# A graph layer on one core: who stores the tenth column, who turns the sums, and node chunks moved in one DMA of 125 partitions

## The chip, the core and the metric

One NeuronCore of a Trainium2 chip runs the whole program. Its engines are TensorE (PE), VectorE (DVE), ScalarE (ACT), GpSimd (POOL) and SyncE (SP), each with its own list of instructions; they wait for each other on semaphores. SP, ScalarE and GpSimd can issue DMAs, and all of them run on the core's 16 DMA engines. The metric is the device time of one execution in microseconds.

## What is computed

100,000 nodes with 32 features, 25,000 edges with 2 x 32 attributes, sorted by their destination. Cut to what matters:

```
h = relu(layernorm(x))
fs = (h @ W2s + b2s).reshape(n, 2, 32);  fd = (h @ W2d + b2d).reshape(n, 2, 32)
en, ev = fs[src], fd[dst]
e = sum(leaky_relu(en + ev, 0.2) * attn, axis=-1)
ee = exp(e - segment_max(e, dst)[dst])
alpha = ee / max(segment_sum(ee, dst)[dst], 1e-9)
msg = softmax(en * edge_attr * alpha, axis=-1)
g = segment_sum(msg, dst).sum(axis=1)
out = x + (h + g) @ W1 + b1
```

## The kernel before

**Nodes.** All nodes pass in 13 chunks (`CHUNKS`) of 125 partitions (`PN`) with 64 rows of 128 bytes each, the last chunk half as large: x + relu(layernorm(x)) @ W1 + b1 goes to `out`. A chunk is fetched into one of three buffers `xm` and stored from it by `move` (L555), in two DMAs, of 112 (`PA`) and of 13 partitions. SP loads the first three (L578, L582), ScalarE loads the others (`node_load`, L801) and stores all (`node_store`, L797).

**Edges.** The 25,000 edges lie in 196 columns of 128 partitions, a block of 64 columns and one of 132. Column 64 (`SHORT_COL`) has 40 edges only. For each column the rows of x at both ends must be fetched. GpSimd does it with one indirect DMA per column and side (`gather`, L644); but the source rows of the last seven columns come row by row from SP (L602), those of two more columns from ScalarE (L815, `fetch_some`), and the 80 rows of the short column from SP (L594). The edges are worked off in 13 groups `GROUPS`, of 16 columns (the last two of 12 and 8), while the chunks pass beside them.

**Sums.** A softmax over all edges of a node follows for each block (`softmax`), then the third part in 19 groups (`GROUPS3`, eight of 8 columns, eleven of 12): VectorE makes the messages and a running sum over them (the scan at L1538). The sum lies feature by column; `third_turn` (L865) on ScalarE copies it into column by feature (L870) as `run_t`, TensorE transposes it (L1047), ScalarE copies that out of PSUM (`third_rows`, L877), TensorE multiplies by W1 (L1054), and VectorE adds the product to the node's row (L1550, semaphore `s_row`). The eight groups of the first block run beside the edge groups, the eleven of the second at the end, where an extra product for the node on the border of the blocks lies too (`BORDER`).

**Row stores.** The last edge of each node holds the finished row, and it overwrites the row that the node chunk stored. So all row stores wait until every chunk is stored (`s_store`). Columns 0 to 5 are stored by SP, row by row (L616, 768 DMAs), columns 6 to 8 by ScalarE (L901), column 9 (`SHARED_COL`) in part by SP (28 rows, L624) and for the rest by ScalarE (100 rows); columns 10 to 195 by GpSimd with one indirect DMA each (`store_rows`, L711), the short column by SP (40 rows, L633). A row that is not the last of its node is skipped. The offsets of the single rows are prepared on VectorE (`scat_far`), go to DRAM and come back on one partition as `store_idx`, from which an engine loads 32 at a time into registers.

**Order.** Each engine's list is written out by hand. ScalarE's generators `fetched` and `stored` are drawn on between its computing steps by `fetch_some(n)` and `store_some(n)`: before, its stores begin behind the last edge group (`store_some(32)`, L949), then 28, 2 and 8 in each pass of the last loop, in the border pass without the 28. SP's list is: first indices, wait for the weights (`s_w`), chunk 0, indices of block 1, attributes of block 0, chunks 1 and 2, attributes of block 1, the 80 short rows, 896 source rows, 768 stores, 28 stores, 40 stores. GpSimd's list is: gathers of all columns, wait for the node stores, stores of all columns from 10 on, each group behind its `s_row`.

Of the kernel before, what the change touches and what calls it, by code (L numbers as in the profile page):

```python
# [5 lines left out]
def gnn_kernel(nc, x, src, dst, edge_attr, W1, b1, W2s, b2s, W2d, b2d, attn, out):  # L6
# [49 lines left out]
    AT_SHARED = AT_SHORT + SHORT  # L56
    AT_ACT = AT_SHARED + EP
# [65 lines left out]
    PA = 112  # L123
# [23 lines left out]
    with ctx:  # L147
# [420 lines left out]
        def _(sp):  # L568
# [10 lines left out]
            load_indices(sp, 1, dst_idx, dst, s_dst[1])  # L579
# [3 lines left out]
            load_attr(sp, 1, edge_attr, s_attr[1])  # L583
# [21 lines left out]
            sp.wait_ge(s_row, 1 + (POOL0 - 1) // N3[0])  # L605
            sp.wait_ge(s_row_idx, 16)
            for b in range(XB):
                sp.wait_ge(s_store[b], 32 * len(range(b, M, XB)))
            for e0 in range(0, EP * STORED, STORED_AT_ONCE):
                e1 = min(e0 + STORED_AT_ONCE, EP * STORED)  # L610
                _, nodes = nc.values_load_multi_w_load_instructions(
                    store_idx[:, e0:e1], engines=[mybir.EngineType.SP], min_val=0, max_val=(N - 1) * ROW_BYTES,
                    skip_runtime_bounds_check_because="a DMA to NOWHERE is skipped")
                for e, v in enumerate(nodes, e0):
                    p, j = e // STORED, e % STORED
                    sp.dma_start(out_bytes[ds(v, ROW_BYTES)], base[p:p + 1, j, :].bitcast(u8), bounds_check="skip_entire_dma"  # L616
                                 ).then_inc(s_single_scat, 16)
            for e0 in range(AT_SHARED, AT_SHARED + SHARED, STORED_AT_ONCE):
                e1 = min(e0 + STORED_AT_ONCE, AT_SHARED + SHARED)
                _, nodes = nc.values_load_multi_w_load_instructions(  # L620
                    store_idx[:, e0:e1], engines=[mybir.EngineType.SP], min_val=0,
                    max_val=(N - 1) * ROW_BYTES, skip_runtime_bounds_check_because="a DMA to NOWHERE is skipped")
                for p, v in enumerate(nodes, e0 - AT_SHARED):
                    sp.dma_start(out_bytes[ds(v, ROW_BYTES)], base[p:p + 1, SHARED_COL, :].bitcast(u8), bounds_check="skip_entire_dma"  # L624
                                 ).then_inc(s_single_scat, 16)
# [9 lines left out]
            sp.wait_ge(s_single_scat, 16 * (EP * STORED + SHARED + SHORT))  # L635

        @block.gpsimd
        def _(pool):
# [66 lines left out]
            for b in range(XB):  # L705
                pool.wait_ge(s_store[b], 32 * len(range(b, M, XB)))  # L706
# [31 lines left out]
        def _(act):  # L738
            load_indices(act, 0, src_idx, src, s_src[0])
            load_indices(act, 1, src_idx, src, s_src[1])  # L740
# [11 lines left out]
            act.dma_start(attn_all, attn.rearrange("a h f -> a (h f)").to_broadcast([P, HF])).then_inc(s_w, 16)  # L752
            act.wait_ge(s_const, 1)
# [47 lines left out]
            def node_load(m):  # L801
                act.wait_ge(s_store[m % XB], 32 * (m // XB))
                move(act, m, True)

# [60 lines left out]
            def third_turn(t):  # L865
                k, u = block_of(t)
                act.wait_ge(s_run, t + 1)
                if t > 1:
                    act.wait_ge(s_tu, t - 1)
                nc.scalar.activation(run_t[k][u % 2], run_of[k][u % 2].rearrange("p f c -> p c f"), ACT.Copy).then_inc(s_runt, 1)  # L870

# [9 lines left out]
            for at, p1, c, n in ((0, EP, 0, STORED), (AT_SHORT, SHORT, POOL0, 1), (AT_SHARED, EP, SHARED_COL, 1), (AT_ACT, EP, STORED, ASTORED)):  # L881
                act.dma_start(scat_rows[at:at + p1 * n, :].rearrange("(p c) w -> p (c w)", c=n), scat_far[0:p1, c:c + n]
                              ).then_inc(s_scat_dram, 16)


            def rows_stored():
                act.wait_ge(s_row_idx, 16)
                act.wait_ge(s_row, 1 + (POOL0 - 1) // N3[0])
                for b in range(XB):
                    act.wait_ge(s_store[b], 32 * len(range(b, M, XB)))  # L890
                for e0 in range(AT_SHARED + SHARED, STORE_ROWS, ASTORED_AT_ONCE):
                    e1 = min(e0 + ASTORED_AT_ONCE, STORE_ROWS)
                    _, nodes = nc.values_load_multi_w_load_instructions(
                        store_idx[:, e0:e1], engines=[mybir.EngineType.Activation],
                        min_val=0, max_val=(N - 1) * ROW_BYTES, skip_runtime_bounds_check_because="a DMA to NOWHERE is skipped")
                    for e, v in enumerate(nodes, e0):
                        if e < AT_ACT:
                            p, j = e - AT_SHARED, SHARED_COL
                        else:
                            p, j = (e - AT_ACT) // ASTORED, STORED + (e - AT_ACT) % ASTORED  # L900
# [10 lines left out]
            for g, (c0, n) in enumerate(GROUPS):  # L911
                m = MBEFORE + g
                t = third_with(g)
                if m == M:

                    node_store(m - 1)
                act.wait_ge(s_ecent, g + 1)
# [3 lines left out]
                nc.scalar.activation(stde[:, 0:2 * n], vare[:, 0:2 * n], ACT.Sqrt, scale=1.0 / F, bias=eps[0:EP, :]).then_inc(s_estd, 1)  # L921
                if m < M:
# [21 lines left out]
                if m == M - 1:  # L944

                    act.wait_ge(s_scat_dram, 64)
# [9 lines left out]
            for t in range(T0[1], NG3):  # L956
# [14 lines left out]
            act.wait_ge(s_act_scat, 16 * (STORE_ROWS - AT_SHARED - SHARED))  # L971
# [154 lines left out]
        def _(dve):  # L1126
# [160 lines left out]
            def node_norm(m):  # L1287
                n = CHUNKS[m][1] * U
                a, ac, sq = (v[:, 0:n, :] for v in (xm[m % XB], centred(m), sqm))
                dve.wait_ge(s_load[m % XB], 32 * (m // XB + 1))  # L1290
# [191 lines left out]
            def third(t):  # L1482
# [194 lines left out]
```

## Time and profile before

| | us |
|---|---|
| runs shown, median (lowest, highest) | 727.0 (725.47, 730.76) |
| the profiled execution's own time | 730.31 |
| its span, first to last instruction | 728.6 |
| busy in it: GpSimd | 544.4 (75%) |
| busy: VectorE | 490.8 (67%) |
| busy: TensorE matmul / weight load | 305.9 / 251.8 |
| busy: ScalarE | 180.6 (25%) |
| moved by DMA | 42.22 MB in 29167 packets |

The issuing of DMAs is not counted as busy, so SP does not appear among the engines, and ScalarE's share leaves its DMAs out. "SPq" and "ACTq" rows of a timeline show that issuing: the start, the time that the run of DMAs took to issue, and their number. "issue" as the reason of idle time means that the engine waited for nothing that the profile shows.

### The profile page before, as it was taken

How to read it: one execution, taken by the hardware profiler on the slowest of the kernel's cores; microseconds unless marked ns; L12 is line 12 of the kernel's file. 1: busy time of each engine (PE TensorE's matmuls, PEld its weight loads, DVE VectorE, ACT ScalarE, POOL GpSimd, SP SyncE). 2: the span in 40 equal slices, each digit the busy share in tenths (PEclk: the TensorE clock that was granted, in tenths of full speed). 3: DMA queues.
4: the chain of work that ended last, by engine and by line, in shares of the span. 5: the costliest groups of instructions: out<-in, count | busy, mean ns of one | idle time of the engine just before them, and what ended most of it. 6: DMA issues, size and time to landing. Idle time of an engine off the chain costs nothing.

```text
span 728.6 us, 11078 instructions
## 1 busy us (share of the span) xinstructions
PE 305.9 (42%) x1873; PEld 251.8 (35%) x1873; DVE 490.8 (67%) x785; ACT 180.6 (25%) x267; POOL 544.4 (75%) x574
## 2 busy tenths in 40 slices
PE   0056555955663656464628262454011211119200
PEld 0056544734453536353526151343011211119100
DVE  6885479899858786868586665474756675896400
ACT  1222133223214242424242312141111211321100
POOL 6777777777777777777777777777777777777774
PEclk9996768879766969695959695766555555555555
DMA  3996475144114323323131211100000000000000
GB/s 60 289 187 122 121 127 114 28 128 114 27 30 111 71 70 70 72 66 75 19 94 15 70 41 16 14 12 9 9 9 11 13 14 13 13 14 15 12 13 7
DMA packets 29167, 42.22 MB, mean 58 GB/s; under 512 B 16364, under 2 KB 25589, under 8 KB 25840
## 3 DMA queue, kind: packets, MB, share of 16 engines
q10 hardware_dynamic: 6451, 22.84, 10.9%
q0 software_dynamic: 18176, 8.79, 8.5%
q1 hardware_dynamic: 4469, 9.88, 6.3%
q14 instruction: 56, 0.46, 0.2%
q8 instruction: 15, 0.25, 0.2%
HBM read 26.06 MB, written 16.04 MB: 58 GB/s over the span
## 4 chain that ended last, share of the span: by engine, by line
POOL 74%; issue 24%; DMA 0%; POOLq 0%
POOL ends L648 50%; POOL out_dram L711 25%; DMA src_idx<-in_src_dram 0%; POOLq L660 0%; POOLq L734 0%; POOLq L661 0%; POOLq L706 0%; POOLq L700 0%; POOLq L708 0%; POOLq L725 0%
## 5 line engine op out<-in xcount | busy, mean ns | idle before, releaser
L648 POOL DMA_INDIRECT ends<-in_x_dram,dst_idx x195 | 185.6, 952 | 59.5 <-issue 59.5
L711 POOL DMA_INDIRECT out_dram<-ends,scat_idx x185 | 180.2, 974 | 56.4 <-issue 56.4
L648 POOL DMA_INDIRECT ends<-in_x_dram,src_idx x186 | 175.9, 946 | 58.5 <-issue 56.4
L1023 PE MATMUL ps_te<-ident,xce 128*128 128x128 f32 x98 | 27.4, 434 | 154.1 <-DVE xce L1371 138.6
L1002 PE MATMUL ps_om<-w_blocks,htm 128*125 128x128 f32 x400 | 79.1, 326 | 0.0
L1023 PEld LDWEIGHTS ps_te<-ident,xce 128*128 128x128 f32 x98 | 17.5, 217 | 161.3 <-DVE xce L1371 141.0
L1002 PEld LDWEIGHTS ps_om<-w_blocks,htm 128*125 128x125 f32 x400 | 67.3, 212 | 0.0
L1047 PE MATMUL ps_te<-ident,ends 128*128 128x128 f32 x49 | 13.5, 394 | 123.9 <-ACT ends L870 118.9
L1314 DVE TENSOR_TENSOR xm<-ps_om,xm 125x512 f32<-125x512 f32 x50 | 33.3, 686 | 45.2 <-PE ps_om L1002 45.2
L1047 PEld LDWEIGHTS ps_te<-ident,ends 128*128 128x128 f32 x49 | 7.2, 190 | 128.0 <-ACT ends L870 121.4
L989 PE MATMUL ps_tm<-ident,xcm 125*128 125x125 f32 x184 | 31.7, 300 | 42.5 <-DVE xcm L1306 25.2
L777 ACT ACTIVATE htm<-ps_tm 128x500 f32<-128x500 f32 x50 | 29.3, 586 | 74.6 <-PE ps_tm L989 55.0
L1001 PE MATMUL ps_om<-bias_parts,ones 128*125 128x128 bf16 x200 | 47.1, 235 | 0.8 <-ACT htm L777 0.8
L989 PEld LDWEIGHTS ps_tm<-ident,xcm 125*128 125x128 f32 x184 | 23.4, 156 | 46.5 <-issue 25.7
L1089 PE MATMUL ps_s<-w2s_blocks,hte 128*128 128x256 f32 x98 | 39.3, 493 | 0.0
L1089 PE MATMUL ps_s<-w2d_blocks,hte 128*128 128x256 f32 x98 | 37.9, 477 | 0.0
L870 ACT ACTIVATE ends<-ends 128x384 f32<-128x384 f32 (+1 forms) x19 | 14.9, 782 | 91.0 <-issue 80.3
L1550 DVE TENSOR_TENSOR ends<-ps_b,ends 128x384 f32<-128x384 f32 (+1 forms) x19 | 9.4, 496 | 41.2 <-PE ps_b L1054 41.2
L795 ACT ACTIVATE small_s<-ps_s 128x512 f32<-128x512 f32 (+1 forms) x25 | 14.7, 588 | 84.2 <-PE ps_s L1089 84.2
L1361 DVE TENSOR_REDUCE ps_few<-ends 128x32 f32<-128x1024 f32 (+2 forms) x13 | 15.1, 1160 | 28.5 <-DMA ends<-in_x_dram,dst_idx 28.5
L1299 DVE TENSOR_REDUCE varm<-sqm 125x64 f32<-125x2048 f32 (+1 forms) x13 | 28.6, 2201 | 6.7 <-ACT sqm L764 6.7
L1293 DVE TENSOR_REDUCE ps_few<-xm 125x64 f32<-125x2048 f32 (+1 forms) x13 | 28.6, 2203 | 3.4 <-DMA xm<-in_x_dram 3.3
(218 smaller groups left out, 833.2 us busy)
## 6 DMA issues: line engine op xcount, KB each, us to landing
ends<-in_x_dram SPq DMA_DIRECT2D x976, 0.1 KB
out_dram<-ends SPq DMA_DIRECT2D x836, 0.1 KB
out_dram<-xm ACTq DMA_DIRECT2D x12, 896.0 KB
xm<-in_x_dram ACTq DMA_DIRECT2D x9, 896.0 KB
out_dram<-ends ACTq DMA_DIRECT2D x484, 0.1 KB
ends<-in_x_dram ACTq DMA_DIRECT2D x256, 0.1 KB
ends<-in_x_dram,dst_idx POOLq DMA_INDIRECT x195, 2.4
ends<-in_x_dram,src_idx POOLq DMA_INDIRECT x186, 2.4
```

Source lines behind the costliest of these rows:

```text
L648: nc.gpsimd.indirect_dma_start(ends[:, side, j, :], None, x, bass.IndirectOffsetOnAxis(ap=idx[:, j:j + 1], axis=0)).then_inc(done, 16)
L711: nc.gpsimd.indirect_dma_start(out, bass.IndirectOffsetOnAxis(ap=idx, axis=0), of, None, bounds_check=largest, oob_is_err=False).then_inc( ...
L777: nc.scalar.activation(htm[u % 2][:], ps_tm[:, 0:4 * PN], ACT.Relu).then_inc(s_htm, 1)
L989: t = nc.tensor.transpose(ps_tm[:, g * PN:(g + 1) * PN], flat(rows[:, a:a + G, :]), ident[0:PN, 0:PN])
L1001: nc.tensor.matmul(o, ones[:, 0:PN], biased("b1"), start=True, stop=False)
L1002: mm = nc.tensor.matmul(o, htm[u % 2][:, g * PN:(g + 1) * PN], w1_blocks[:], start=False, stop=True)
L1023: t = nc.tensor.transpose(ps_te[:, o * EP:(o + 1) * EP], flat(xce[:, side, c + a * G:c + (a + 1) * G, :]), ident[0:EP, 0:EP])
L1047: mm = nc.tensor.transpose(ps_te[:, a * EP:(a + 1) * EP], flat(run_t[k][u % 2][:, a * G:(a + 1) * G, :]), ident[0:EP, 0:EP])
L1089: mm = nc.tensor.matmul(o, rows_t[a], w[:], start=False, stop=f == len(factors) - 1)
L1293: V.reduce_sum(summ[:, 0:n], a, AX.X).then_inc(s_msum, 1)
L1299: V.reduce_sum(varm[:, 0:n], sq, AX.X).then_inc(s_mvar, 1)
L1314: V.tensor_tensor(o, ps_om[u % 2][0:PN, :], o, ALU.add).then_inc(s_done, 1)
```

## The change

A chunk moves in one DMA of all 125 partitions, and its semaphores count 16 a chunk in place of 32. Column 9 is ScalarE's alone; SP's list of 28 stores goes, and SP waits for the first row group only (it needs columns 0 to 5). `third_turn` goes, and VectorE makes the copy right behind its scan. ScalarE begins its row stores in the last two edge groups. The source indices of block 1 are issued by ScalarE behind the weights; the destination indices and attributes of block 1 are issued by ScalarE, not by SP.

```diff
-    ASTORED = 3
+    ASTORED = 4
     ASTORED_AT_ONCE = 32
-
-    SHARED_COL = STORED + ASTORED
-    SHARED = 28
-    POOL0 = SHARED_COL + 1
+    POOL0 = STORED + ASTORED
...
         def move(engine, m, out_of_x):
             u, n = CHUNKS[m]
-            for p0, p1 in ((0, PA), (PA, PN)):
-                here = xm[m % XB][p0:p1, 0:n * U, :]
-                there = slice(u * U, (u + n) * U)
-                if out_of_x:
-                    engine.dma_start(here, x_n[p0:p1, there, :]).then_inc(s_load[m % XB], 16)
-                else:
-                    engine.dma_start(out_n[p0:p1, there, :], here).then_inc(s_store[m % XB], 16)
+            here = xm[m % XB][:, 0:n * U, :]
+            there = slice(u * U, (u + n) * U)
+            if out_of_x:
+                engine.dma_start(here, x_n[:, there, :]).then_inc(s_load[m % XB], 16)
+            else:
+                engine.dma_start(out_n[:, there, :], here).then_inc(s_store[m % XB], 16)
...
             move(sp, 0, True)
-            load_indices(sp, 1, dst_idx, dst, s_dst[1])
             load_attr(sp, 0, edge_attr, s_attr[0])
             for m in range(1, XB):
                 move(sp, m, True)
-            load_attr(sp, 1, edge_attr, s_attr[1])
...
-            sp.wait_ge(s_row, 1 + (POOL0 - 1) // N3[0])
+            sp.wait_ge(s_row, 1)
...
             load_indices(act, 0, src_idx, src, s_src[0])
-            load_indices(act, 1, src_idx, src, s_src[1])
             load_single(act, src, dst, s_single_idx)
...
             act.dma_start(attn_all, attn.rearrange("a h f -> a (h f)").to_broadcast([P, HF])).then_inc(s_w, 16)
+            load_indices(act, 1, src_idx, src, s_src[1])
             act.wait_ge(s_const, 1)
...
+            load_indices(act, 1, dst_idx, dst, s_dst[1])
+            load_attr(act, 1, edge_attr, s_attr[1])
...
+                if g >= NG - 2:
+                    store_some(8)
                 act.wait_ge(s_ecent, g + 1)
...
                 nc.scalar.activation(stde[:, 0:2 * n], vare[:, 0:2 * n], ACT.Sqrt, scale=1.0 / F, bias=eps[0:EP, :]).then_inc(s_estd, 1)
+                if g >= NG - 2:
+                    store_some(6)
...
+                if g >= NG - 2:
+                    store_some(8)
                 for i in range(len(UNITS[g])):
                     edge_small(g, i)
                 if t is not None:
-                    third_turn(t)
                     third_rows(t)
...
                 else:
-                    store_some(28)
-                third_turn(t)
-                store_some(2)
+                    store_some(30)
                 third_rows(t)
                 if t + 1 < NG3:
                     third_flags(t + 1)
-                    store_some(8)
+                    store_some(10)
                     third_exp(t + 1)
...
                 V.tensor_tensor_scan(flat(now), flat(f_by_c(cont_f[t % 2][:], n)), flat(msg), 0.0, ALU.mult, ALU.add).then_inc(s_run, 1)
+                dve.wait_ge(s_run, t + 1)
+
+                if t > 1:
+                    dve.wait_ge(s_tu, t - 1)
+                V.tensor_copy(run_t[k][u % 2], now.rearrange("p f c -> p c f")).then_inc(s_runt, 1)
                 yield
-                dve.wait_ge(s_run, t + 1)
```

## Rows read from the trace of the kernel before

**Rows 1.** The chain that ended last, by engine and line, shares of the span.

```profile
by line: POOL ends L648 49.5%; POOL out_dram L711 24.9%; issue 24.0%; DMA src_idx<-in_src_dram 0.3%; POOLq L660 0.1%; POOLq L734 0.0%; POOLq L661 0.0%; POOLq L700 0.0%; POOLq L706 0.0%; POOLq L708 0.0%; POOLq L725 0.0%
```

**Rows 2.** POOL's timeline (start, us, engine, line) and the landing of its stores.

```profile
552.03 0.97 POOL L711 DMA_INDIRECT out_dram<-ends,scat_idx  x1 [0.30 <-issue]
...
719.28 0.97 POOL L711 DMA_INDIRECT out_dram<-fix_rows,fix_idx  x1 [0.30 <-issue]
...
DMA to landing us min/median/max: 2.1/2.1/3.2
```

**Rows 3.** SP's timeline: start, us of issuing, line, DMAs.

```profile
80.69 380.03 SPq L602 DMA_DIRECT2D ends<-in_x_dram  x896
463.04 242.23 SPq L616 DMA_DIRECT2D out_dram<-ends  x768
707.21 5.56 SPq L624 DMA_DIRECT2D out_dram<-ends  x28
715.05 12.43 SPq L633 DMA_DIRECT2D out_dram<-ends  x40
```

**Rows 4.** ScalarE's timeline: row stores and one turn.

```profile
527.75 8.06 ACTq L901 DMA_DIRECT2D out_dram<-ends  x28
535.92 0.87 ACT L870 ACTIVATE ends<-ends 128x384 f32<-128x384 f32 x1 [9.56 <-issue]
...
687.01 27.30 ACTq L901 DMA_DIRECT2D out_dram<-ends  x70
```

**Rows 5.** SP's wait at the start; timeline of the start.

```profile
SPq L561 <- DMA hte<-in_L_gnn_attn_dram: 10.3, 1, 10.3
...
0.88 2.25 ACTq L498 DMA_DIRECT2D src_idx<-in_src_dram  x5
...
16.15 1.43 SPq L498 DMA_DIRECT2D dst_idx<-in_dst_dram  x4
...
19.76 1.44 SPq L504 DMA_DIRECT2D er<-in_edge_attr_2x_dram  x4
```

**Rows 6.** SP's fetches, ns min/median/max, in 23:33, 33:56, 212.3:227.3, 227.3:239.8, 117.4:120.2.

```profile
L594 SPq DMA_DIRECT2D ends<-in_x_dram x28: 227/228/299, 23.5 to 32.8; - x28
...
L594 SPq DMA_DIRECT2D ends<-in_x_dram x8: 227/2567/7013, 32.8 to 55.8; - x8
...
L602 SPq DMA_DIRECT2D ends<-in_x_dram x33: 227/228/1150, 212.3 to 227.3; - x33
...
L602 SPq DMA_DIRECT2D ends<-in_x_dram x33: 227/228/273, 227.3 to 239.8; - x33
...
L602 SPq DMA_DIRECT2D ends<-in_x_dram x9: 227/228/228, 117.5 to 120.0; - x9
```

**Rows 7.** Windows: last two columns DMA share and GB/s; start, a load, a store.

```profile
20.00:40.00 20.00, 0.00 (x0) 0.00 (x0) 17.20 (x19) 3.54 (x3) 15.12 (x17) 1.00 1.10 275
...
216.80:221.00 4.20, 0.00 (x0) 0.00 (x0) 4.10 (x8) 1.97 (x2) 3.00 (x4) 0.60 0.89 239
221.90:225.50 3.60, 0.62 (x3) 0.62 (x4) 3.11 (x4) 2.16 (x2) 2.81 (x3) 0.50 0.94 284
```

**Rows 8.** The chunk stores by line, ns of issue; the largest attribute load.

```profile
L563 ACTq DMA_DIRECT2D out_dram<-xm x26: 328/382/544, 56.0 to 435.1; - x26
...
er<-in_edge_attr_2x_dram SPq DMA_DIRECT2D x1, 2640.0 KB
```

**Rows 9.** Turn and scan by line, and VectorE's wait for gathers (L1361).

```profile
L870 ACT ACTIVATE ends<-ends x19: 656/868/875, 239.2 to 685.1; 128x384 f32<-128x384 f32 x11, 128x256 f32<-128x256 f32 x8
...
L1538 DVE TENSOR_TENSOR_SCAN ends<-cont_f,ps_om x11: 952/953/954, 529.7 to 678.8; 128x384 f32<-128x384 f32 x11
...
  DMA ends<-in_x_dram,dst_idx: 28.5, 5
```

**Rows 10.** VectorE's timeline, first group of the second block.

```profile
529.68 0.95 DVE L1538 TENSOR_TENSOR_SCAN ends<-cont_f,ps_om 128x384 f32<-128x384 f32 x1
...
540.01 0.56 DVE L1550 TENSOR_TENSOR ends<-ps_b,ends 128x384 f32<-128x384 f32 x1 [4.60 <-PE ps_b L1054]
```

More of the change, by code:

```diff
@@ L46, in gnn_kernel @@
     ROW_BYTES = 4 * F
-    ASTORED = 3
+    ASTORED = 4
     ASTORED_AT_ONCE = 32
-    SHARED_COL = STORED + ASTORED
-    SHARED = 28
-    POOL0 = SHARED_COL + 1
+    POOL0 = STORED + ASTORED
     AT_SHORT = EP * STORED
-    AT_SHARED = AT_SHORT + SHORT
-    AT_ACT = AT_SHARED + EP
+    AT_ACT = AT_SHORT + SHORT
     STORE_ROWS = AT_ACT + EP * ASTORED
@@ L122, in gnn_kernel @@
     PN = 125
-    PA = 112
     NN = N // PN
@@ L602, in _ @@
                     sp.dma_start(ends[p:p + 1, 0, j, :].bitcast(u8), x_bytes[ds(v, ROW_BYTES)]).then_inc(s_single, 16)
-            sp.wait_ge(s_row, 1 + (POOL0 - 1) // N3[0])
+            sp.wait_ge(s_row, 1)
             sp.wait_ge(s_row_idx, 16)
             for b in range(XB):
-                sp.wait_ge(s_store[b], 32 * len(range(b, M, XB)))
+                sp.wait_ge(s_store[b], 16 * len(range(b, M, XB)))
             for e0 in range(0, EP * STORED, STORED_AT_ONCE):
@@ L616, in _ @@
                     sp.dma_start(out_bytes[ds(v, ROW_BYTES)], base[p:p + 1, j, :].bitcast(u8), bounds_check="skip_entire_dma"
[L617 to L624, printed above, removed]
                                  ).then_inc(s_single_scat, 16)
@@ L634, in _ @@
                                  ).then_inc(s_single_scat, 16)
-            sp.wait_ge(s_single_scat, 16 * (EP * STORED + SHARED + SHORT))
+            sp.wait_ge(s_single_scat, 16 * (EP * STORED + SHORT))
         @block.gpsimd
@@ L705, in _ @@
             for b in range(XB):
-                pool.wait_ge(s_store[b], 32 * len(range(b, M, XB)))
+                pool.wait_ge(s_store[b], 16 * len(range(b, M, XB)))
             largest = pool.to_reg(N - 1)
@@ L801, in node_load @@
             def node_load(m):
-                act.wait_ge(s_store[m % XB], 32 * (m // XB))
+                act.wait_ge(s_store[m % XB], 16 * (m // XB))
                 move(act, m, True)
+            load_indices(act, 1, dst_idx, dst, s_dst[1])
+            load_attr(act, 1, edge_attr, s_attr[1])
             def rows_fetched():
@@ L863, in third_exp @@
                 nc.scalar.activation(z[k], z[k], ACT.Exp).then_inc(s_ez, 1)
[L865 to L870, printed above, removed]
             def third_rows(t):
@@ L880, in _ @@
             act.wait_ge(s_scat_far, 2)
-            for at, p1, c, n in ((0, EP, 0, STORED), (AT_SHORT, SHORT, POOL0, 1), (AT_SHARED, EP, SHARED_COL, 1), (AT_ACT, EP, STORED, ASTORED)):
+            for at, p1, c, n in ((0, EP, 0, STORED), (AT_SHORT, SHORT, POOL0, 1), (AT_ACT, EP, STORED, ASTORED)):
                 act.dma_start(scat_rows[at:at + p1 * n, :].rearrange("(p c) w -> p (c w)", c=n), scat_far[0:p1, c:c + n]
@@ L889, in rows_stored @@
                 for b in range(XB):
-                    act.wait_ge(s_store[b], 32 * len(range(b, M, XB)))
-                for e0 in range(AT_SHARED + SHARED, STORE_ROWS, ASTORED_AT_ONCE):
+                    act.wait_ge(s_store[b], 16 * len(range(b, M, XB)))
+                for e0 in range(AT_ACT, STORE_ROWS, ASTORED_AT_ONCE):
                     e1 = min(e0 + ASTORED_AT_ONCE, STORE_ROWS)
@@ L896, in rows_stored @@
                     for e, v in enumerate(nodes, e0):
[L897 to L900, printed above, removed]
+                        p, j = (e - AT_ACT) // ASTORED, STORED + (e - AT_ACT) % ASTORED
                         act.dma_start(out_bytes[ds(v, ROW_BYTES)], base[p:p + 1, j, :].bitcast(u8), bounds_check="skip_entire_dma"
@@ L944, in _ @@
                 if m == M - 1:
-                    act.wait_ge(s_scat_dram, 64)
+                    act.wait_ge(s_scat_dram, 48)
                     act.dma_start(store_idx, scat_rows.rearrange("(a p) w -> a (p w)", a=1)).then_inc(s_row_idx, 16)
@@ L970, in _ @@
                 pass
-            act.wait_ge(s_act_scat, 16 * (STORE_ROWS - AT_SHARED - SHARED))
+            act.wait_ge(s_act_scat, 16 * (STORE_ROWS - (AT_ACT)))
         @block.tensor
@@ L1289, in node_norm @@
                 a, ac, sq = (v[:, 0:n, :] for v in (xm[m % XB], centred(m), sqm))
-                dve.wait_ge(s_load[m % XB], 32 * (m // XB + 1))
+                dve.wait_ge(s_load[m % XB], 16 * (m // XB + 1))
                 if m:
```

## The prediction, made before the changed kernel ran

> **What bounds the kernel now.** I read the page first, then the chain that ended last, then the timelines of SP and POOL, then the windows.
>
> The page shows GpSimd (POOL) busy 75% of the span and VectorE 67%, and its chain is POOL and its own "issue" time throughout, with 0.3% for a DMA at the start [rows 1]: it never waits for another engine. It issues 568 indirect DMAs at 1.25 us (gathers) and 1.28 us (stores). Its last one starts at 719.28 and ends at 720.25 [rows 2]; landing takes 2.1 us from the start, at most 3.2 [rows 2], so POOL's work is done at 721.4 to 722.5.
>
> That is 6 to 7 us before the end of the span, 728.6. SP fills the difference. Its timeline has no gap worth the name from 80.69 us on: 896 row fetches in 380.03 us, 768 row stores in 242.23, 28 stores in 5.56, 40 stores in 12.43, with 1.9 to 2.3 us between two lists in which it loads registers [rows 3]. It ends at 715.05 + 12.43 = 727.48, and 1.1 us later the span is over. So there are two nearly equal bounds, **SP at 727.5 and POOL at 720.3** before their landings. ScalarE's last 70 row stores start at 687.01 and take 27.30: 714.3 [rows 4].
>
> All numbers below are of the profiled execution, 730.31 us with a span of 728.6 (1.7 us outside it). The median of the runs is 727.0, 3.3 us lower; I carry differences over unchanged.
>
> **The change, part by part.**
>
> *The tenth column.* SP loses its 28 stores and the register load before them: from 707.21, where they start, to 715.05, where the next list starts [rows 3], 7.84 us. SP would end at 727.48 - 7.84 = 719.6, the span at 720.8 by SP and at about 722 by POOL. ScalarE gets 28 more, some 8.1 us at the rate of its row "x28, 8.06" [rows 4]. But 22 stores move into each of the last two edge groups, 44 in all, and its loop runs 40 per pass in place of 38, less 2 in the border pass. Before the last list it has issued 414 now, about 456 after; 56 remain instead of 70, so it ends near 714.3 - 14 x 0.39 = 709. Not a bound. SP's weaker wait (the first row group instead of the second) frees nothing: both were done 200 us earlier.
>
> *SP's start.* SP waits 10.3 us for the weights until 15.35 [rows 5]. Four source-index DMAs no longer precede them on ScalarE's queue (five take 2.25 us, so 1.8 us earlier). SP also drops four index DMAs (1.43), the four DMAs of the second attribute block (1.44 [rows 5]) and one of each pair of moves (three, at 0.38 each as the chunk stores [rows 8], 1.1): 4.1 us. Together 5.9 us. I take none of it as gain, because right behind, between 33 and 56 us, SP is held up: 8 row fetches have a median of 2567 ns, where 28 before them had 228 [rows 6]. The DMA engines are full then, share 1.10 [rows 7], with 9.3 MB of chunks and attributes (three chunks of 1.0, attributes of 2.0 and 4.2, of which the largest DMA is 2.6 [rows 8]). The change puts 4.2 MB of that on ScalarE's queue but moves no fewer bytes. Bounds: 5.9 us gained, and 10 us lost if the rows in SP's queue get through later behind the longer-lasting chunk DMAs. I take 2 us lost.
>
> *A node chunk in one DMA.* 26 moves become 26 DMAs instead of 52. Each DMA of ScalarE costs it 0.38 us of issue [rows 8], so 20 + 26 halves to 23, 9 us saved on an engine that is no bound: nothing. What matters is how long the chunk stands in the way of SP's rows. Now a load has a DMA share of 0.89 over 4.2 us, 239 GB/s, and a store 0.94 over 3.6 us, 284 GB/s: nearly all 16 engines work [rows 7]. SP pays for the store: the 33 fetches (one register load among them) from 212.3 to 227.3 take 15.0 us with a store in them, the next 33, 227.3 to 239.8, take 12.5 [rows 6]. That is 2.5 us a store, in single issues of up to 1150 ns against 228 [rows 6]. A load alone costs nothing: the nine fetches from 117.4 to 120.2, behind one, have at most 228 ns [rows 6]. No row shows a 125-row DMA. Bounds per store: 0 (if the new one loads the engines less and lets SP through) and 7.5 us (if it lasts three times as long and holds SP for as long). With some 10 stores in SP's fetching (13, 26 DMAs [rows 8], less two in the crowded start and the last, half as large), that is 25 us gained to 50 us lost. The value I take is the nearest row's, 2.5 us as now, plus 1 us in all for longer queues.
>
> Two sentences of the Trainium skill pull in opposite directions here. "DMA: Bandwidth & Descriptors", "Why a DMA increments its semaphore by 16 and not by 1", says that a DMA from SP or ScalarE runs on the largest number of engines up to 16 that divides its row count, which is 16 for 112 rows and 5 for 125; the trace agrees for 112 (share 0.89 to 0.94). Its "Rules for kernel authors" call two DMAs over disjoint partitions pointless and want one. By the first rule the time would be the slower rival's below, by the second the forecast's.
>
> *The turns on VectorE.* 19 copies leave ScalarE (656 to 875 ns [rows 9]) and come to VectorE between the scan and the closing product. Nearest rows there: 0.56 us for 128x384 elements of an elementwise operation [rows 10], 0.95 for the 384-element scan [rows 9]. I take 0.6: 11 us in all. VectorE is idle 28.5 us for gathers [rows 9] and 4.6 before a row add such as the one at 540 [rows 10], so this lies beside other work. Behind the copy TensorE's transposes come earlier, since ScalarE's turn of the first group of the second block waited from 530.6 (end of the scan) to 535.92 behind 28 row stores [rows 4, 10]. But the next ScalarE step still stands behind 30 of them, so the row add comes out about where it is. POOL's cover: the row of the first group of the second block is added by 540.57, and POOL wants it at 552.03 [rows 10, 2], 11.5 us of slack. The new stores in the last two edge groups (22 a group, about 7 us of issue and one register load of 2.3) lie mostly in ScalarE's waits; no more than the 18 us that they take in both groups could be added, nothing at best. I take 4 us, inside the slack. If that cover is gone, each further us is a us of the end. The copies could also slow POOL, by at most as long as they last, 11 us, or not at all; its store beside VectorE's work lasts 0.97 us as does the last one, beside none [rows 2]: I take 0.
>
> **Sum.** SP: 727.48 - 7.84 + 2 + 1 = 722.6, with landing 1.1 more 723.7. POOL: 722. The later is SP, a span of 723.7, 4.9 us less than 728.6; 727.0 - 4.9 = **722 us**. The most that can be had is POOL's end, 6.6 us or 0.9%: not 1%, which is about what a measurement here can tell from no change.
>
> **The rivals.**
>
> *Slower: the chunk no longer spreads, and its stores hold SP three times as long.* If 125 rows go over 5 of 16 engines at the rate per engine of now, a chunk takes 239/(16 x 0.89) x 5 = 84 GB/s, 12 us for a load, and by 284 GB/s and 0.94, 94 GB/s, 11 us for a store. The stall of 2.5 us in 3.6 us of store becomes up to 7.5; I take 3 to 5 us more for 10 stores, 30 to 50 us. SP ends at 749.6 to 769.6, the time is 749 to 769, centre 758. For it: SP's fetches all follow each other with no wait to absorb a loss, and its start is held by full DMA engines already [rows 6, 7]. Against it: a store on fewer engines moves less at a time, and it is the store at 284 GB/s, not the load at 239, that holds SP. It decides as soon as all shifts of SP together exceed 7.8 us past its own 719.6. Chance 0.37.
>
> *Level: SP gains nothing, or the gain is lost again by a few us*, by a startup later by up to 10 us or one to three us more per store: 725 to 734. Chance 0.14, a part of it above 1% slower.
>
> *POOL must wait for its rows.* VectorE and ScalarE fall 12 us or more behind in the last edge groups and the second softmax, and POOL stands at 552. Price: one us for each past 11.5; with 16 us late 4.5 us, 726. For it: the 44 stores. Against: the waits they fall into. Chance 0.04.
>
> *Better than the sum:* the store stall goes, SP ends far before POOL, the time is POOL's: 720.4. Within the forecast's chance, 0.45, whose own range is 719 to 725.
>
> **Numbers.** Likeliest 722. Range 718 to 757: the lower end is POOL's end less the scatter of the runs, the upper end takes in about half of the slower rival's cases and leaves 0.18 above it. Faster by over 1% (below 719.7) 0.08, from scatter at POOL's bound; within 1% 0.50; slower by over 1% 0.42, the slower rival and a part of the level one.
>
> **What would show it.** Right: SP's timeline without the list of 28 and ending at 720 to 725; POOL's last operation still at 719 to 720; 33 fetches with a store in them in about 15 us. The slower rival: chunk windows with a DMA share near 0.3 for 10 us, SP's fetches ending at 490 to 510 and not at 460.7. The third rival: a wait of POOL for a VectorE row near 552. The forecast is wrong if SP's fetches end more than 7.8 us later than now.

## The result, and the profile of the changed kernel

The changed kernel takes 751.3 us (median of 4 runs, 743.6 to 754.5) where the kernel before takes 727.2 in the same comparison: 1.0329 times as long, 95% interval 1.028 to 1.0377. The forecast was 722 and lay on the wrong side; the slower rival, centred on 758, is what came. The profiled execution of the changed kernel is its longest: 754.54 us, with a span of 752.5. Times and ratios of the experiments are of runs in the core's faster state: one run each of e2, e4 and e8 was in a slower one and is left out.

SP's timeline after, beside [rows 3] (start, us of issuing, line, DMAs):

```profile
14.04 0.26 SPq L555 DMA_DIRECT2D xm<-in_x_dram  x1
14.34 0.35 SPq L499 DMA_DIRECT2D er<-in_edge_attr_2x_dram  x1
14.73 0.70 SPq L555 DMA_DIRECT2D xm<-in_x_dram  x2
17.71 80.99 SPq L586 DMA_DIRECT2D ends<-in_x_dram  x80
100.96 391.59 SPq L594 DMA_DIRECT2D ends<-in_x_dram  x896
494.88 242.36 SPq L608 DMA_DIRECT2D out_dram<-ends  x768
739.41 12.01 SPq L617 DMA_DIRECT2D out_dram<-ends  x40
```

Read it against [rows 3] as a sum, for SP still sets the end. Its last issue ends at 739.41 + 12.01 = 751.42, before it was 727.48: 23.9 us later. Of these, +20.3 are there when the list of 896 begins (100.96 for 80.69); +11.6 come in the list itself (391.59 for 380.03); -7.6 is the tenth column, as there is now 2.2 us between the 768 stores and the last list where there were 9.8; -0.4 and +0.1 are the lengths of the store lists. The 80 short fetches begin 5.8 us *earlier* than before (17.71 for 23.53) and end 20 us later.

What holds them is seen in their single issues (ns min/median/max, the 76 from 25.8 us on), where [rows 6] had 7013 as the longest, and in the landing of the first attribute DMA. Before, the same DMA landed 11.4 us after its issue at 17.6; now, issued at 14.3, it takes 47.8. Both times one chunk is ahead of it in SP's queue; now ScalarE's queue moves the 4.2 MB of block 1 beside it as well:

```profile
L586 SPq DMA_DIRECT2D ends<-in_x_dram x76: 227/228/11029, 25.8 to 98.5; - x76
...
L499 SPq DMA_DIRECT2D er<-in_edge_attr_2x_dram x1: 352/352/352, 14.3 to 14.3; - x1
...
DMA to landing us min/median/max: 47.8/47.8/47.8
```

VectorE tells the same of the chunks. Its first pass over them (L1274) waits 51.4 us in all for their loads, 3.3 before. The group is shown first, then from its timeline the first two reads; before, they came at 27.00 and 33.49:

```profile
L1274 DVE TENSOR_REDUCE ps_few<-xm 125x64 f32<-125x2048 f32 (+1 forms) x13 | 28.6, 2203 | 51.4 <-DMA xm<-in_x_dram 51.4
```

```profile
34.61 2.29 DVE L1274 TENSOR_REDUCE ps_few<-xm 125x64 f32<-125x2048 f32 x1 [8.50 <-DMA xm<-in_x_dram]
...
78.11 2.29 DVE L1274 TENSOR_REDUCE ps_few<-xm 125x64 f32<-125x2048 f32 x1 [38.88 <-DMA xm<-in_x_dram]
```

The windows of the start and of one store (issued at 172.58) follow, with DMA share and GB/s last, beside [rows 7]. First the kernel before from 40 us on, then the changed one:

```profile
40.00:60.00 20.00, 12.81 (x80) 12.20 (x81) 15.39 (x11) 6.93 (x9) 15.12 (x17) 0.93 1.00 185
60.00:80.00 20.00, 14.33 (x75) 13.91 (x75) 8.43 (x8) 3.12 (x7) 15.11 (x17) 0.67 0.64 157
```

```profile
20.00:40.00 20.00, 0.00 (x0) 0.00 (x0) 10.31 (x13) 0.74 (x1) 15.12 (x17) 1.00 1.08 190
40.00:60.00 20.00, 0.00 (x0) 0.00 (x0) 0.00 (x0) 2.45 (x2) 15.12 (x17) 1.00 0.81 134
60.00:80.00 20.00, 0.00 (x0) 0.00 (x0) 1.89 (x1) 0.00 (x0) 15.12 (x17) 1.00 0.36 114
...
172.50:184.00 11.50, 8.73 (x39) 6.82 (x40) 9.16 (x10) 4.37 (x6) 8.76 (x10) 0.66 0.42 128
...
178.80:186.00 7.20, 7.20 (x40) 5.59 (x39) 6.08 (x9) 1.19 (x2) 5.37 (x7) 0.90 0.39 132
186.00:196.20 10.20, 7.52 (x68) 7.09 (x66) 9.12 (x12) 2.35 (x4) 7.76 (x9) 1.00 0.14 33
```

Before, the 20 us from 20 on moved 275 GB/s and the next 20 moved 185; now it is 190 and 134. From 60 to 80 us the DMA engines are busy 36% of the time, while TensorE, VectorE and ScalarE stand nearly still and SP's issues are held. The start times and lengths of the single packets say how many pieces of a transfer are under way at once (a row of a chunk is one piece of 8 KB): in the changed kernel five from 60 to 80 us, in the kernel before mostly sixteen from 20 to 60. In the middle of a chunk's load it is five now and sixteen with the pair of DMAs.

The store is seen in the same packets. The load that ScalarE issued at 167.11 still moves until 179.0, so the window from 172.5 on holds more than half of it. Then come the store's own pieces, five at a time until 186.0 and one at a time until 196.2: a share of 0.39 over 7.2 us and of 0.14 over another 10.2, where [rows 7] had 0.94 over 3.6 us. So one engine finishes 10 us behind the other four. That it also has SP's single rows to move would fit, but the trace does not number the engines, so this is not shown. The slower rival had expected "near 0.3 for 10 us".

That a 125-row DMA runs on five engines, and one of 112 rows on sixteen, is what the Trainium skill states ("DMA: Bandwidth & Descriptors", "Why a DMA increments its semaphore by 16 and not by 1"); this trace agrees, with the five and the sixteen pieces just counted.

POOL waits once for a row, 9.8 us, and its last operation stands 10.7 us later than in [rows 2]. Its timeline:

```profile
551.51 0.97 POOL L695 DMA_INDIRECT out_dram<-fix_rows,fix_idx  x1 [0.30 <-issue]
562.33 0.97 POOL L695 DMA_INDIRECT out_dram<-ends,scat_idx  x1 [9.84 <-DVE ends L1535]
...
730.02 0.97 POOL L695 DMA_INDIRECT out_dram<-fix_rows,fix_idx  x1 [0.30 <-issue]
```

The chain that ended last was POOL alone in [rows 1]. It is now this, by engine:

```profile
DVE 25%; POOL 17%; DMA 16%; PE 12%; issue 11%; ACT 7%; ACTq 5%; another core or an unknown queue 5%; DVEq 0%; POOLq 0%
```

### Where the 11.6 us in the list come from

SP's own timeline merges the list, so its inside is read from the start times of the 896 fetches. After every 32 SP loads registers for the next ones. Apart from these stops, a fetch mostly comes every 0.32 us in both kernels. Issues longer than 228 ns add 23.9 us before and 18.1 after: the chunk moves hold the *issue* less than they did. But the 27 stops inside the list, measured from fetch to fetch, add up to 71.4 us before and 89.2 after, with nearly the same median (2.50 and 2.53). The difference sits in eight of them, 4.1 to 6.5 us long (before, one of 4.7 and one of 3.6 stand out). Seven begin 3 to 10 us behind the issue of a chunk store, the eighth just ahead of one. One is between these two rows, behind the store issued at 172.58:

```profile
L594 SPq DMA_DIRECT2D ends<-in_x_dram x24: 227/228/229, 172.5 to 179.9; - x24
...
L594 SPq DMA_DIRECT2D ends<-in_x_dram x32: 227/228/301, 184.1 to 194.8; - x32
```

From the start at 179.9 to 184.1 there are 4.3 us unrounded, not one issue of the 24 was held, and the register load was. The stops take 17.8 us more and all other steps together 6.2 less: the +11.6 of the list. Over 12 stores that is about 1 us each.

### The profile page after: what moved, and what is told of

Its sections match the earlier page's. It is cut to its first block, busy times and chain, and to the rows that moved or that the text cites. A ratio compares the mean times of both kernels' runs of the same rounds, so it can differ in the third digit from the quotient of the medians.

```text
span 752.5 us, 11050 instructions
## 1 busy us (share of the span) xinstructions
PE 299.9 (40%) x1873; PEld 245.8 (33%) x1873; DVE 500.8 (67%) x804; ACT 166.8 (22%) x248; POOL 545.5 (72%) x574
## 3 DMA queue, kind: packets, MB, share of 16 engines
q10 hardware_dynamic: 6119, 27.24, 11.6%
## 4 chain that ended last, share of the span: by engine, by line
DVE 25%; POOL 17%; DMA 16%; PE 12%; issue 11%; ACT 7%; ACTq 5%; another core or an unknown queue 5%; DVEq 0%; POOLq 0%
POOL out_dram L695 17%; DMA out_dram<-xm 13%; PE ps_s L1070 3%; PE ps_om L983 3%; DMA xm<-in_x_dram 3%; DVE ps_few L1274 3%; DVE xcm L1277 3%; DVE xcm L1287 2%; PE ps_tm L970 2%; DVE xm L1295 2%; ACTq L879 2%; DVE leak L1360 1%; DVE vare L1347 1%; DVE ps_few L1342 1%
## 5 line engine op out<-in xcount | busy, mean ns | idle before, releaser
L983 PE MATMUL ps_om<-w_blocks,htm 128*125 128x128 f32 x400 | 75.4, 315 | 0.0
L983 PEld LDWEIGHTS ps_om<-w_blocks,htm 128*125 128x125 f32 x400 | 64.1, 202 | 0.0
L1274 DVE TENSOR_REDUCE ps_few<-xm 125x64 f32<-125x2048 f32 (+1 forms) x13 | 28.6, 2203 | 51.4 <-DMA xm<-in_x_dram 51.4
L761 ACT ACTIVATE htm<-ps_tm 128x500 f32<-128x500 f32 x50 | 29.3, 586 | 73.2 <-PE ps_tm L970 51.8
L1035 PE MATMUL ps_b<-w_blocks,ut 128*128 128x128 f32 x98 | 23.8, 400 | 43.8 <-ACT ut L858 43.8
L858 ACT ACTIVATE ut<-ps_te 128x384 f32<-128x384 f32 (+1 forms) x19 | 8.5, 446 | 124.9 <-issue 80.3
L1035 PEld LDWEIGHTS ps_b<-w_blocks,ut 128*128 128x128 f32 x98 | 19.1, 281 | 50.1 <-ACT ut L858 50.1
L779 ACT ACTIVATE small_s<-ps_s 128x512 f32<-128x512 f32 (+1 forms) x25 | 14.7, 589 | 88.0 <-PE ps_s L1070 88.0
```

The source lines that it names most:

```text
L761: nc.scalar.activation(htm[u % 2][:], ps_tm[:, 0:4 * PN], ACT.Relu).then_inc(s_htm, 1)
L983: mm = nc.tensor.matmul(o, htm[u % 2][:, g * PN:(g + 1) * PN], w1_blocks[:], start=False, stop=True)
L1035: mm = nc.tensor.matmul(ps_b[0:EP, a * G * F:(a + 1) * G * F], ut[:, a * EP:(a + 1) * EP], w1_blocks[:], start=True, stop=True)
L1274: V.reduce_sum(summ[:, 0:n], a, AX.X).then_inc(s_msum, 1)
```

## The experiments

The theory after the result (A): the one DMA of 125 rows puts its bytes on few DMA engines; SP's rows wait behind them, mostly at the start, where chunks and 6.2 MB of attributes are under way. The rivals: (B) it is the moved loads of block 1, now on ScalarE's queue beside SP's; (C) it is the later stores and loads that hold SP; (D) the turns and early stores cost POOL and the node path. All ratios below are to the kernel before, timed on the same chip in the same comparison, with 95% intervals.

### 1 to 3: undo one part, or both

e1_after_split is the changed kernel with the chunk in two DMAs again; the five waits on their semaphores count 32 again.

```diff
-            here = xm[m % XB][:, 0:n * U, :]
...
-                engine.dma_start(here, x_n[:, there, :]).then_inc(s_load[m % XB], 16)
...
+            for p0, p1 in ((0, PA), (PA, PN)):
+                here = xm[m % XB][p0:p1, 0:n * U, :]
...
+                    engine.dma_start(here, x_n[p0:p1, there, :]).then_inc(s_load[m % XB], 16)
```

> The changed kernel with chunks moved in two DMAs (112 and 13) again. Theory 1, the 125-row DMA is the cause of all the loss: SP's fetches end some 6 us before 460.7, the 80 short rows take 50 to 55 us and not 81, POOL waits for no row, SP ends near 719.6 and POOL at 720.3; span 720 to 723, time 719 to 722, 0.6 to 1.1% under before. Theory 2, the attribute block on ScalarE's queue is the cause: the 80 rows still take 70 us or more, VectorE still waits over 30 us for a chunk at the start; time 735 to 745.

Measured: 724.8 us, ratio 0.9959 (0.9933 to 0.9984). SP's timeline:

```profile
19.47 57.04 SPq L588 DMA_DIRECT2D ends<-in_x_dram  x80
78.78 380.36 SPq L596 DMA_DIRECT2D ends<-in_x_dram  x896
461.62 242.39 SPq L610 DMA_DIRECT2D out_dram<-ends  x768
706.18 12.01 SPq L619 DMA_DIRECT2D out_dram<-ends  x40
```

SP ends at 718.2, POOL's last operation stands at 719.76 and waits for no row; the span is 722.3. So the split alone takes back all of the loss, and the rest of the change is worth 0.4%. The time is still 3 us above the 719 to 722 that was expected; the reason is given below, under the good case. VectorE's wait for chunks is still 17.3 us here, so the moved loads do delay chunks, but nothing that sets the end.

e2_after_order has the single DMA of the changed kernel, with the block 1 loads where they were:

```diff
             move(sp, 0, True)
+            load_indices(sp, 1, dst_idx, dst, s_dst[1])
             load_attr(sp, 0, edge_attr, s_attr[0])
             for m in range(1, XB):
                 move(sp, m, True)
+            load_attr(sp, 1, edge_attr, s_attr[1])
...
             load_indices(act, 0, src_idx, src, s_src[0])
+            load_indices(act, 1, src_idx, src, s_src[1])
...
-            load_indices(act, 1, src_idx, src, s_src[1])
...
-            load_indices(act, 1, dst_idx, dst, s_dst[1])
-            load_attr(act, 1, edge_attr, s_attr[1])
```

> The changed kernel with the loads of block 1 (source and destination indices, attributes) back in their old places, chunks still in one DMA. Theory 1: the start stays late, the 80 rows take over 70 us, time 740 to 750. Theory 2: the start is as before (80 rows in about 55 us, begin at 23.5), only the 11.6 us of the 896 fetches stay; SP ends at 727.5 - 7.8 + 11.6 = 731, time 730 to 733.

Measured: 748.7 us, ratio 1.0294 (1.0238 to 1.035), where the changed kernel has 1.0329 (1.028 to 1.0377). The order gives nothing back that stands clear of the noise: rival B falls as the cause of the loss. Its profiled execution is the one left out, 760.6 us, so no row of it is used.

e3_after_both undoes both, that is the two diffs above together: what remains is the tenth column, the turns and the early stores.

> The changed kernel with both undone; the tenth column, the turns on VectorE and ScalarE's early row stores remain. By all theories SP ends at 727.5 - 7.8 = 719.6 and POOL at 720.3: span about 722, time 720 to 722. If the turns or the early stores cost something on the way to the end, it is above that, and POOL or ScalarE shows the wait.

Measured: 724.8 us, ratio 0.9963 (0.9936 to 0.9989), the same as e1, and like it above what was expected (720 to 722). With two DMAs per chunk, too, it makes no difference which queue the loads are on.

### 4 to 6: the one part alone, and its halves

e4_before_single is the kernel before with only the single DMA (the diff of e1 the other way round).

> The kernel before with chunks in one DMA of 125 and nothing else. Theory 1: SP ends 20 + 12 us later, at about 759, time 750 to 760. Theory 2: the start hardly changes, SP ends 12 us later, time 737 to 741. If both changes are needed together for the late start, this run is at the lower end and the one with chunks split again is near 722.

Measured: 756.8 us, ratio 1.0392 (1.0301 to 1.0483). Alone the edit costs at least what the whole change does (1.0329); that it costs more, as the tenth column's 7.84 us would have it, lies inside the intervals. Even the issue of the four attribute DMAs is held now, 16.4 us where it was 1.44 [rows 5]:

```profile
18.30 16.37 SPq L504 DMA_DIRECT2D er<-in_edge_attr_2x_dram  x4
37.01 62.84 SPq L593 DMA_DIRECT2D ends<-in_x_dram  x80
102.10 385.41 SPq L601 DMA_DIRECT2D ends<-in_x_dram  x896
```

POOL waits for rows in it too, 14.7 us, though turns and early stores are as they were: that wait comes from the chunk DMA, and D falls. The first attribute DMA lands after 29.5 us here, 11.4 before and 47.8 in the changed kernel: so the moved loads (B) do slow it further, without an effect on the time that could be measured.

e5_first_three moves only the loads of the first three chunks in one DMA (`one = out_of_x and m < XB`), e6_later all moves but these:

```diff
+            one = out_of_x and m < XB
-            for p0, p1 in ((0, PA), (PA, PN)):
+            for p0, p1 in (((0, PN),) if one else ((0, PA), (PA, PN))):
...
-                    engine.dma_start(here, x_n[p0:p1, there, :]).then_inc(s_load[m % XB], 16)
+                    engine.dma_start(here, x_n[p0:p1, there, :]).then_inc(s_load[m % XB], 32 if one else 16)
```

> The kernel before, only the loads of chunks 0, 1 and 2 in one DMA each. If the loss comes at the start: the 80 short rows end near 100 us as with all chunks in one DMA (99.85) and not at 78.4, the 896 fetches take 380 us as before, POOL waits some 10 us for the row of the first group of the second block; SP ends at about 749, time 746 to 750. If the later chunks make the loss: time 727 to 731.

> The kernel before, all moves but the first three loads in one DMA. If the loss comes at the start: the 80 rows end near 80 us, the 896 fetches take 385 to 392, POOL waits for no row; SP ends 5 to 12 us later, time 732 to 739. By the stall of the slower rival (three times as long in each store) the fetches would take 410 us or more and the time be 757 or more.

Measured: e5 751.0 us, ratio 1.033 (1.0268 to 1.0392); e6 737.8 us, ratio 1.0148 (1.0089 to 1.0207). SP's lists of e5, then those of e6:

```profile
35.69 67.43 SPq L595 DMA_DIRECT2D ends<-in_x_dram  x80
105.41 378.81 SPq L603 DMA_DIRECT2D ends<-in_x_dram  x896
```

```profile
23.60 58.51 SPq L595 DMA_DIRECT2D ends<-in_x_dram  x80
85.48 386.32 SPq L603 DMA_DIRECT2D ends<-in_x_dram  x896
```

Three DMAs out of 26 bring 3.3%: the 896 begin 24.7 us late and then run as before. The other moves bring 6.3 us inside the list (stops of 87.7 us in sum for 71.4, held issues of 14.6 for 23.9) and 4.8 ahead of it. So C is real, but the smaller half. A wait of POOL of some 10 us was expected of e5 and there was none; e6 alone has only 0.3 us of it. The wait needs both parts.

### 7 to 9: where the pair is cut

In the kernel before, PA is the first row of the second DMA: 112, so 112 and 13 rows. Three values were tried, each an edit of one number.

```diff
-    PA = 112
+    PA = 120
```

> The kernel before with each chunk in DMAs of 120 and 5 rows. If a DMA runs on the largest number of engines up to 16 that divides its rows, these are 15 and 5 engines: windows of a load keep a DMA share of 0.8 or more, time 727 to 730. If any first part that isn't a multiple of 16 is slow, it is above 740, like the 125-row DMA.

> As the last, with 119 and 6 rows: one row less in the first DMA, by the divisor rule 7 and 6 engines. If the rule holds, a load lasts over twice as long at a share of 0.4 to 0.5, the 80 rows end between 85 and 95 us, time 734 to 745. If only the size or number of DMAs counts, it is the same as with 120 and 5 within 1 us.

> The kernel before with each chunk in DMAs of 80 and 45 rows: 16 engines with 5 rows and, by the divisor rule, 15 engines with 3, so 8 rows on 15 engines and 5 on the last. If 120 and 5 rows were slow because of 9 rows instead of 8 on the first five engines, this run is within 2 us of before (725 to 729). If 15 engines are the trouble as such (each holding whole groups of rows that collide), the 8 KB pieces last longer again and the time is 730 to 740.

Measured: 120 and 5 rows 743.1 us, ratio 1.0196 (1.0117 to 1.0275), well above what was expected; 119 and 6 rows 753.2 us, 1.0354 (1.0275 to 1.0433), above it too; 80 and 45 rows 737.7 us, 1.0109 (1.0076 to 1.0142). Their lists of 896, one kernel each, in that order:

```profile
87.83 389.14 SPq L602 DMA_DIRECT2D ends<-in_x_dram  x896
```

```profile
97.17 392.91 SPq L602 DMA_DIRECT2D ends<-in_x_dram  x896
```

```profile
83.06 385.58 SPq L602 DMA_DIRECT2D ends<-in_x_dram  x896
```

119 = 7 x 17 has no divisor between 7 and 17, and in the middle of a transfer seven pieces are under way; with 120 rows it is fifteen, with 125 five, with 112 and with 80 sixteen. So it is the divisor that sets how wide a transfer runs, not the number of DMAs. The times of 120 and of 119 rows differ in the same sense, though their intervals touch. But 120 and 5 rows, with fifteen pieces under way, should have been free, and were not. In the packets a piece of 8 KB takes 0.55 us (load) and 0.51 us (store), in the kernel before 0.47 and 0.41, with 80 and 45 rows 0.55 and 0.46. Of the two outcomes put down for 80 and 45 rows, the one for trouble with 15 engines as such came (730 to 740, and pieces that last longer). So a cut with 15 engines in it costs 1.1 to 2.0% here. Why its pieces last longer the runs don't say.

### 10 to 12: fewer bytes ahead of SP's rows

If A holds, what is ahead of SP's 80 rows matters more than the width. e10_attributes_late takes the 4.2 MB of block 1's attributes from there in the kernel before and puts them behind the 80 rows on SP; e11_first_three_late does it in e5, e12_after_late in the changed kernel, where the line removed is ScalarE's `load_attr(act, 1, edge_attr, s_attr[1])`.

```diff
             for m in range(1, XB):
                 move(sp, m, True)
-            load_attr(sp, 1, edge_attr, s_attr[1])
...
+            load_attr(sp, 1, edge_attr, s_attr[1])
```

> The kernel before, the attributes of block 1 loaded by SP behind the 80 short rows and not ahead of them. Theory: what stands before the first row on the lowest engine is served at 14 to 15 GB/s whatever the others do (0.63 MB before the first row at 61 us). Then 0.30 MB less ahead of it brings the first row to about 40 us and the end of the 80 rows from 78.4 to 57 to 62; SP ends near 710 and POOL sets the end, time 720 to 724. If the rows were held by the number of DMAs or pieces in SP's queue and not by bytes, the 80 rows end above 70.

> The first three loads in one DMA each (751 us with the attributes ahead) and the attributes of block 1 behind the 80 rows. Theory of the bytes: 0.75 MB ahead of the first row on the lowest engine, served by 65 to 68 us instead of 86; the 80 rows end near 83 and not at 103, SP ends at 730 to 733, time 729 to 734. If the loss is in the 125-row DMA itself (its issue or its own length) and not in what it shares the engine with, the time stays above 744.

> The changed kernel, every chunk in one DMA, with the attributes of block 1 on SP's queue behind the 80 short rows. Theory: of the 24 us, about 20 come from bytes that stand on the lowest engine ahead of the first rows and go when the attributes go; the 6 to 12 us that the later one-DMA chunks cost SP's fetches stay; the tenth column gives 7.8 back. So the 80 rows end near 65 us instead of 98.7, POOL waits for no row, SP ends at 720 to 727, time 722 to 730. If the first chunk DMAs are slow as such, the 80 rows end above 85 and the time is above 740.

Measured: e10 723.5 us, ratio 0.9924 (0.9907 to 0.9941), better than before and after; its 80 rows end at 51.8 us, earlier than the 57 to 62 that were expected. SP's lists:

```profile
21.79 30.00 SPq L593 DMA_DIRECT2D ends<-in_x_dram  x80
51.84 1.40 SPq L504 DMA_DIRECT2D er<-in_edge_attr_2x_dram  x4
55.49 387.85 SPq L602 DMA_DIRECT2D ends<-in_x_dram  x896
445.66 241.85 SPq L616 DMA_DIRECT2D out_dram<-ends  x768
...
697.34 12.52 SPq L633 DMA_DIRECT2D out_dram<-ends  x40
```

The 80 rows take 30.0 us instead of 54.9, SP is done at 709.9, 17.6 us earlier, and POOL's bound, at 719.26 as before, sets the end: span 721.8. It needs nothing of the change. What is left above it is POOL's own issue.

e11: 726.8 us, ratio 0.9971 (0.9953 to 0.9989), where e5 had 751.0 and 729 to 734 was expected. The three single DMAs are the same as in e5; the bytes beside them are gone, and most of the loss with them:

```profile
20.66 45.81 SPq L594 DMA_DIRECT2D ends<-in_x_dram  x80
66.52 2.51 SPq L504 DMA_DIRECT2D er<-in_edge_attr_2x_dram  x4
72.74 393.18 SPq L603 DMA_DIRECT2D ends<-in_x_dram  x896
```

Its 80 rows end at 66.5 us, e5's at 103.1: how long they wait goes with the bytes ahead of them, as A says. (These rows are of an execution of 735.6 us, 8.8 above the median.) The narrow loads have not become free, though. The kernel to set beside e11 is e10, which has the same order and spread loads: there the list of 896 begins at 55.49, here at 72.74. So the three narrow loads still cost SP 17.3 us, where with the attributes ahead they cost 24.7. The time shows only 3.4 us of it (726.8 for 723.5), because in e10 SP is done some 10 us ahead of POOL.

e12: 746.1 us, ratio 1.025 (1.0211 to 1.0289), and 722 to 730 had been expected. SP's start did as it should (the rows end at 65.2 for 98.7), and over half of the gain is lost again behind it. Its lists, then the waits of SP and of ScalarE, then ScalarE's timeline:

```profile
17.68 47.54 SPq L586 DMA_DIRECT2D ends<-in_x_dram  x80
65.27 1.41 SPq L499 DMA_DIRECT2D er<-in_edge_attr_2x_dram  x4
68.93 397.36 SPq L595 DMA_DIRECT2D ends<-in_x_dram  x896
482.55 242.28 SPq L609 DMA_DIRECT2D out_dram<-ends  x768
727.00 12.01 SPq L618 DMA_DIRECT2D out_dram<-ends  x40
```

```profile
SPq L601 <- DMA out_dram<-xm: 14.0, 1, 14.0
...
ACT htm L762 <- DMA out_dram<-xm: 25.0, 1, 25.0
```

```profile
65.72 0.29 ACTq L557 DMA_DIRECT2D out_dram<-xm  x1
...
102.11 0.28 ACTq L555 DMA_DIRECT2D xm<-in_x_dram  x1
102.89 0.59 ACT L762 ACTIVATE htm<-ps_tm 128x500 f32<-128x500 f32 x1 [25.03 <-DMA out_dram<-xm]
...
473.73 0.28 ACTq L557 DMA_DIRECT2D out_dram<-xm  x1
```

ScalarE's first chunk store is issued at 65.72, half a us after SP's 4.2 MB of attributes, and ScalarE, which wants that store landed before it loads the next chunk, stands still until 102. The attributes cost a spread store time too: in e10 the one issued at 55.28 lets the next load go at 82.07, 26.8 us later, and ScalarE idles 16.0 us before it (the profile calls this issue, but the load goes 0.8 us behind the store's last piece); the narrow one takes 36.4 us.

By the fourth chunk the early start is used up, and the last chunk store is issued at 473.73, in the changed kernel at 473.96; before it was 434.73, and 435.57 in e10. So it is not the moved bytes that make the node path late at its end. It is 39 us late in both, 43 in e4, which has the single DMA alone, and 7 in e11, whose later chunks are spread; in the changed kernel this stood hidden behind SP's still later fetches. In e12 SP ends its fetches at 466.3, only 5.6 us later than before the change, and then waits 14.0 us for the last chunk store before its own stores may begin: 482.55. This was a second bound, 19.5 us above the 463.04 of [rows 3]. POOL, too, still waits 8.3 us for a row, where none was expected. So moving the bytes cures the start alone; the later one-DMA chunks cost the node path by themselves.

## Why the prediction was wrong

**The step that failed** is in the part on the node chunk, "the value I take is the nearest row's, 2.5 us as now, plus 1 us in all", and with it "SP's start", "I take 2 us lost", between bounds of -5.9 and +10. The start measured +20.3 us, twice the upper bound. The list measured +11.6 in place of +1. The other terms held: the tenth column -7.84 (measured -7.6 on SP), no wait of POOL with the split (none in e1), and there the span of about 722 set by POOL (722.3 in e1, POOL's last operation at 719.8). A slip of 0.1 us is of no weight: the parts named for SP's start add up to 5.8, not 5.9, and 5.8 is by how much the 80 fetches began earlier.

**How it failed.** The nearest row for the chunk, [rows 7], was of another thing: a DMA of 112 rows beside one of 13. The working had the engine count in hand, with 84 GB/s and 12 us a load in the slower rival, and did not carry it to the one place where it had to be multiplied: the start, where [rows 7] show share 1.10 and [rows 6] an issue held 7.0 us. At full engines there is no slack, and three chunks at 84 GB/s are 36 us one after another, where at 239 GB/s they are 13. Those 23 us more, with SP's rows behind them, belonged into the upper bound of "SP's start". In the packets the last piece of the first three chunks ends at 86.5 us, and at 37.9 before. "Moves no fewer bytes" was true over all 16 engines and false for the fullest. As an estimate by the rule of the Trainium skill ("DMA: Bandwidth & Descriptors", "Why a DMA increments its semaphore by 16 and not by 1"; the packets carry no engine number), the fullest engine has 8 rows of each of the three chunks and a sixteenth of the attributes ahead of SP's first row before, 0.60 MB, and 25 rows of each after, 1.02 MB; that row moves at 61.1 us and at 83.8. That is 13 and 15 GB/s from the first chunk's issue on. It is no fixed rate: by the same count e10 (0.33 MB, 35.0 us) comes to 17 and e11 (0.75 MB, 51.4 us) to 21. Their expectations had taken 14 to 15, and the 80 rows ended earlier than they said (51.8 us for 57 to 62, and 66.5 for 83).

**The slower rival** was right in its sign, its size (749 to 769, centre 758; measured 751.3, and 756.8 for its one edit alone), its sight in the windows and in SP's fetches "ending at 490 to 510" (492.55). It was wrong in its place. It charged 3 to 5 us to each of ten stores, held in their issue. The issues were held less than before, and register loads more, about 1 us a store; e5 and e6 put two thirds of the loss in the three first loads. By the Trainium skill's rule for the engines ("DMA: Bandwidth & Descriptors", "Why a DMA increments its semaphore by 16 and not by 1"), the rival was the likelier; the pieces under way in e4 and e8 agree with the rule. The advice that the prediction set against it ("Rules for kernel authors") is given for two transfers to disjoint halves that both spread over all 16 engines, and does not reach a pair of which the joined one runs on five: e4 joined them and lost 3.9%.

**POOL waits for its rows** (chance 0.04) did happen, 9.8 us near 552, through the chunk DMAs and not the 44 stores it was put down to: e1 has the stores and no wait, e4 the wait and not the stores. It does not set the end, since SP is later.

**The size of the good case.** "The time is POOL's: 720.4" was 4 us too low even so. The spans came out as forecast, but a difference to a profiled execution 3.3 us above its median was carried to the median; e1's median is 724.8 with a span of 722.3. All that the rest of the change brings is 0.4%.

## What to carry to other kernels

Count the DMA engines that a transfer gets before joining or cutting it, and price it at the fullest engine, not at the mean of all: what stands behind it in the stretch with full queues pays, here 80 rows of 128 bytes at the kernel's start. When an engine's issue is held at the start, ask first which bytes are ahead of it that nobody wants yet; moving 4.2 MB behind the rows brought 0.8%, the whole change without the single DMA 0.4% (the intervals touch). And after such a move look for the bound that stood behind the first: in e12 SP's stores waited for the last chunk store, late all along and unseen.

## What the runs showed of the hardware

- The number of 8 KB pieces under way in the middle of a transfer is 16 for DMAs of 112 or 80 rows, 15 for 120, 7 for 119 and 5 for 125.
- A chunk cut at 120 and 5 or at 80 and 45 rows is slower than at 112 and 13 (1.0196 and 1.0109), though nearly as many pieces are under way; a piece lasts 0.55 us for a load against 0.47. The cause stays open.
- Beside narrow chunk moves some of SP's register loads last longer (4.1 to 6.5 us for 2.5, in eight of 27), and not only its DMA issues; in e6, whose later moves alone are narrow, the stops add up to 87.7 us, in e5, whose first loads alone are, to 70.9. Whether the store or the load does it was not tried by itself.
- A DMA lands later for bytes that another queue has under way: ScalarE's 1 MB store took up to 36 us beside SP's 4.2 MB of attributes (e12), and SP's first attribute DMA 47.8 us with ScalarE's 4.2 MB beside it, 20.4 without (e12), each time behind one narrow chunk.
